# Style attention: softmax sums of all heads in one bank, one masked reciprocal per batch, moments normalised after they are moved

### Which function is being tuned?

```python
def _L1_xattn_ref(x, mask, kv, kv_mask, Wq, bq, Wk, bk, Wv, bv):
    ...
    attn = jnp.einsum('bhqd,bhdk->bhqk', q * scale, k)
    attn = jnp.where(kv_mask[:, :, None, :], attn, -jnp.inf)
    attn = jax.nn.softmax(attn, axis=-1)
    mean = jnp.einsum('bhqk,bhkd->bhqd', attn, v)
    ex2 = jnp.einsum('bhqk,bhkd->bhqd', attn, v * v)
    std = jnp.sqrt(jax.nn.relu(ex2 - mean * mean))
    ...
    xn = _masked_instance_norm(x, mask)
    out = (xn * std + mean) * mask.astype(x.dtype)
    return out
```

### What does the change do?

The sums of all 16 heads gather in `ps_d` over the whole batch: the weights are no longer 32 columns of ones but, for each group, 8 columns of ones at that group's place and zeros elsewhere. One copy, one logarithm, one exponential and one refinement per batch replace four, and the product with -1 takes the mask of positions in. The moments are copied raw by ScalarE (VectorE did it) as soon as the value matmuls are done, and moved; the reciprocals are written to DRAM, spread to the channels' layout by four DMAs, and VectorE normalises there. The masking of the output at the end goes. ScalarE's four reductions of x are spread over steps 4, 6, 7 and 8. The queue's loads of `xc` come in two halves, and its other issues are reordered. Core of the diff:

```diff
@@ sync
+                def place_recips(b):
+                    ...
+                    sp.wait_ge(recips_made, n_made)
+                    ...
+                    sp.dma_start(recip_rows, newton[:, :]).then_inc(recips_written, DMA)
+                    sp.wait_ge(recips_written, n_written)
+                    for g in range(GROUPS):
+                        row = 64 * (g % 2)
+                        src = recip_rows.rearrange("(h x) t -> h x t", h=4)[:, 8 * g:8 * g + 1, :]
+                        sp.dma_start(recip_b[row:row + 64, g // 2, :], src.to_broadcast([4, D, T])
+                                     ).then_inc(recips_placed, DMA)
...
                         for kind in range(2):
                             place_rows(b, par, 0, kind)
-                    if not (pre or first):
-                        move_moments(b - 1, 1 - par, 3)
+                    if late:
+                        place_recips(b - 1)
                     if not pre:
                         place_max(b, par, 1)
-                        move_moments(b, par, 0)
+                        move_moments(b, 0)
@@ scalar
-                def copy_den(b, g, first=False):
-                    act.wait_ge(weighed, HG * b + 2 * g + 2)
-                    if not (first and g == 0):
-                        act.wait_ge(refined, GROUPS * b + g)
+                def copy_raw(b, g, first=False):
+                    act.wait_ge(values_summed, GROUPS * b + g + 1)
+                    if not (first and g < 2):
+                        act.wait_ge(moments_moved[g % 2], MOVES * DMA * (2 * b + g // 2))
+                    nc.scalar.activation(raw[:, g % 2, :], ps_m[:, :], ACT.Copy).then_inc(raw_copied, 1)
+
+                def copy_den(b, first=False):
+                    act.wait_ge(weighed, HG * (b + 1))
+                    if not first:
+                        act.wait_ge(newton_made, b)
                     nc.scalar.activation(den[:, :], ps_d[:, :], ACT.Copy).then_inc(den_copied, 1)
...
+                        if s == 1 and late:
+                            copy_raw(b - 1, GROUPS - 1, second)
+                        if kind != "pre" and s in (5, 9, 13):
+                            copy_raw(b, (s - 5) // 4, first)
                         if kind != "pre":
-                            if s == 1 and not first:
-                                copy_den(b - 1, GROUPS - 1)
-                            if s in (5, 9, 13):
-                                copy_den(b, (s - 5) // 4, first)
                             exp_pair(b, s, 1, first)
...
+                            if s == 1:
+                                copy_den(b - 1, second)
+                            if s == 2:
+                                take_log(b - 1, second)
+                            if s == 3:
+                                rough_recip(b - 1)
+                            if s in (4, 6, 7, 8):
+                                sums(b - 1, (4, 6, 7, 8).index(s), second)
+                            if s == 9:
+                                square_mean(b - 1, second)
+                            if s == 11:
+                                root(b - 1)
@@ vector
-                def make_moments(b, g, first=False):
-                    ...
-                    nc.vector.scalar_tensor_tensor(out=moments[:, g % 2, :], in0=newton[:, :], scalar=-1.0,
-                                                   in1=raw[:, :], op0=ALU.mult, op1=ALU.mult
-                                                   ).then_inc(moments_made, 1)
+                def keep_recips(b):
+                    dve.wait_ge(refined, b + 1)
+                    dve.wait_ge(keep_b_made, b + 1)
+                    nc.vector.scalar_tensor_tensor(out=newton[:, :], in0=newton[:, :], scalar=-1.0,
+                                                   in1=keep_b[:, :], op0=ALU.mult, op1=ALU.mult
+                                                   ).then_inc(recips_made, 1)
+
+                def scale(b, l, first=False):
+                    if l == 0:
+                        for i in range(2):
+                            dve.wait_ge(moments_moved[i], 2 * MOVES * DMA * (b + 1))
+                        dve.wait_ge(recips_placed, GROUPS * DMA * (b + 1))
+                        ...
+                    nc.vector.tensor_tensor((mean, work)[l][:, :, :], (raw_mean, raw_second)[l][:, :, :],
+                                            recip_b[:, :, :], ALU.mult).then_inc(scaled, 1)
...
-                def finish(b):
-                    dve.wait_ge(shifted, b + 1)
-                    nc.vector.tensor_tensor(xf[:, :, :], xf[:, :, :],
-                                            keep_b[:, :].unsqueeze(1).to_broadcast([P, CT, T]), ALU.mult
-                                            ).then_inc(finished, 1)
...
+                        if s == 4 and late:
+                            newton_in(b - 1)
+                        if s == 5 and late:
+                            keep_recips(b - 1)
+                        if s == 8 and late:
+                            scale(b - 1, 0, second)
@@ tensor
                         if half == 0 and not (first and g == 0):
-                            pe.wait_ge(den_copied, GROUPS * b + g)
                             pe.wait_ge(raw_copied, GROUPS * b + g)
+                    if i == 0 and is_sum and hg == 0 and not first:
+                        pe.wait_ge(den_copied, b)
                     for h in range(4):
-                        lhs = ones[:, :] if is_sum else (
+                        lhs = place[:, g, :] if is_sum else (
                             vv[:, par, 2 * half + i, 4 * g + h, :, :].rearrange("p d e -> p (d e)"))
                         ins = nc.tensor.matmul((ps_m, ps_d)[is_sum][2 * D * h:2 * D * h + 2 * D, :],
                                                lhs, probs[:, hg % 2, h, i, :],
-                                               start=(half == 0 and i == 0),
-                                               stop=(half == 1 and i == 1))
+                                               start=(half == 0 and i == 0 and (g == 0 or not is_sum)),
+                                               stop=(half == 1 and i == 1 and (g == GROUPS - 1 or not is_sum)))
+                    if i == 1 and half == 1 and not is_sum:
+                        ins.then_inc(values_summed, 1)
```

More of the change, by code:

```diff
@@ L1379, in style_phase @@
         den = sb("den", [P, T])
-        raw = sb("raw", [P, T])
+        raw = sb("raw", [P, 2, T])
         rough = sb("rough", [P, T])
         newton = sb("newton", [P, T])
-        moments = sb("moments", [P, 2, T])
-        mean = sb("mean", [P, 2, CT, T])
-        second = sb("second", [P, 2, CT, T])
+        recip_b = sb("recip_b", [P, CT, T])
+        raw_mean = sb("raw_mean", [P, CT, T])
+        raw_second = sb("raw_second", [P, CT, T])
+        mean = sb("mean", [P, CT, T])
+        square = sb("square", [P, CT, T])
         xf = sb("xf", [P, CT, T])
@@ L1409, in style_phase @@
             sem(n) for n in ("ident_made", "odd_made", "ones_made", "ones_placed"))
-        xc_loaded, xc_hi_made, xc_lo_made = sem("xc_loaded"), sem("xc_hi_made"), sem("xc_lo_made")
+        xc_loaded = [sem(f"xc_loaded{i}") for i in range(2)]
+        xc_hi_made, xc_lo_made = sem("xc_hi_made"), sem("xc_lo_made")
         keep_loaded, key_made, mask_placed = sem("keep_loaded"), sem("key_made"), sem("mask_placed")
@@ L1440, in _, with load_xc @@
             def _(sp):
-                def load_xc(b):
-                    sp.dma_start(xc[:, 0, :, :], x_v[b]).then_inc(xc_loaded, DMA)
-                    sp.dma_start(xc[:, 1, :, :], c_v[b]).then_inc(xc_loaded, DMA)
+                def load_xc(b, kind):
+                    if not (isinstance(b, int) and b < 1):
+                        n_split = counted_to(sp, 2 * (b - 1) + kind + 1)
+                        sp.wait_ge(ident_made, 1)
+                        sp.wait_ge(xc_lo_made, n_split)
+                    sp.dma_start(xc[:, kind, :, :], (x_v, c_v)[kind][b]).then_inc(xc_loaded[kind], DMA)
                 def load_keep(b):
@@ L1507, in place_max, with move_moments @@
                                      ).then_inc(max_placed[half], DMA)
-                def move_moments(b, par, g):
-                    n_moments_made = counted_to(sp, GROUPS * b + g + 1)
+                def move_moments(b, g):
+                    n_raw_copied = counted_to(sp, GROUPS * b + g + 1)
+                    n_scaled = counted_to(sp, 2 * b)
                     sp.wait_ge(ident_made, 1)
-                    sp.wait_ge(moments_made, n_moments_made)
-                    for l, dst in enumerate((mean, second)):
+                    sp.wait_ge(raw_copied, n_raw_copied)
+                    if g == 0 and not (isinstance(b, int) and b < 1):
+                        sp.wait_ge(scaled, n_scaled)
+                    for l, dst in enumerate((raw_mean, raw_second)):
                         row = 64 * (g % 2)
```

(102 more changed lines are left out.)

118 lines of the change are left out of this document (59 added, 59 removed).

### What did one profiled run look like?

How to read it: one execution, slowest core, us unless ns; L and a number is a source line. 1 busy time by engine, 2 the same in 40 slices (tenths; PEclk the granted TensorE clock), 3 DMA queues, 4 the chain that set the end, 5 groups by cost and what they waited for, 6 DMA issues and landing times. The chain is left out here.

```text
span 1954.2 us, 32868 instructions
## 1 busy us (share of the span) xinstructions
PE 1637.2 (84%) x11072; PEld 1118.9 (57%) x11072; DVE 1223.8 (63%) x2391; ACT 992.9 (51%) x2099; POOL 319.8 (16%) x334
## 2 busy tenths in 40 slices
PE   5888889878888888589999999179888888888983
PEld 4777777767777777478888888033232232322310
DVE  5777777778777777632222221277787787877842
ACT  3666666656666666631111111015656565666664
POOL 3011111111111112122222221000120210202102
PEclk9999999999999999789999999569999998999987
DMA  6344444544444444421000000545455534554301
GB/s 199 70 98 102 100 98 114 158 111 126 116 116 116 115 114 125 149 81 33 33 33 32 33 22 22 154 115 115 101 142 117 139 79 127 139 123 109 100 26 45
DMA packets 137340, 192.83 MB, mean 99 GB/s; under 512 B 20252, under 2 KB 72100, under 8 KB 137220
## 3 DMA queue, kind: packets, MB, share of 16 engines
q1 hardware_dynamic: 134116, 180.79, 36.1%
q0 software_dynamic: 3104, 10.49, 1.8%
HBM read 89.56 MB, written 42.47 MB: 68 GB/s over the span
## 5 line engine op out<-in xcount | busy, mean ns | idle before, releaser
L1840 DVE TENSOR_REDUCE style_mx<-style_ps_a 128x2 f32<-128x1024 f32 x256 | 305.0, 1218 | 48.2 <-PE style_ps_a L2044 48.0
L1718 ACT ACTIVATE style_probs<-style_ps_s 128x1024 f32<-128x1024 f32 x256 | 261.3, 1021 | 133.7 <-PE style_ps_s L2068 133.6
L455 ACT ACTIVATE attn_sc<-attn_sc,attn_neg_max 128x256 f32<-128x256 f32 x512 | 254.4, 502 | 79.1 <-DVE attn_neg_max L613 77.9
L1166 DVE TENSOR_TENSOR mlp_g_lo<-mlp_g,mlp_g_hi 128x512 fp32r<-128x512 f32 x64 | 50.5, 789 | 277.1 <-POOL mlp_g_hi L1063 277.1
L613 DVE CUSTOM_DVE_ANT_0 attn_sc<-attn_sc,attn_mask_add 128x256 f32<-128x256 f32 x512 | 210.6, 467 | 18.4 <-DVE attn_sc L602 0.2
L465 ACT ACTIVATE attn_probs_t<-attn_ps_t 128x1024 f32<-128x1024 f32 x128 | 130.9, 1023 | 159.8 <-PE attn_ps_t L822 159.6
L2068 PEld LDWEIGHTS style_ps_s<-style_q_stack,style_k_stack 51*128 51x128 f32 x512 | 50.3, 193 | 282.0 <-ACT style_probs L1718 244.7
L602 DVE TENSOR_TENSOR attn_sc<-attn_ps_s,attn_mask_mul 128x1024 f32<-128x1024 f32 x128 | 155.6, 1216 | 82.6 <-PE attn_ps_s L810 60.0
L1119 ACT ACTIVATE mlp_g<-mlp_ps_h,mlp_b_col 128x256 f32<-128x256 f32 x128 | 53.8, 472 | 297.4 <-PE mlp_ps_h L1223 297.4
L2068 PE MATMUL style_ps_s<-style_q_stack,style_k_stack 51*128 51x512 f32 x512 | 135.4, 525 | 68.9 <-ACT style_probs L1718 59.1
L822 PE MATMUL attn_ps_t<-attn_ident,attn_sc 128*128 128x128 f32 x1024 | 137.6, 279 | 17.1 <-ACT attn_probs_t L465 17.0
(11 more groups left out here) (173 smaller groups left out, 3566.3 us busy)
## 6 DMA issues: line engine op xcount, KB each, us to landing
attn_q_stack<-attn_qk_hi SPq DMA_DIRECT2D x256, 64.0 KB, 2.1
style_qk_rows<-style_qk_hi SPq DMA_DIRECT2D x32, 512.0 KB, 2.8
attn_k_stack<-attn_qk_hi SPq DMA_DIRECT2D x240, 64.0 KB, 2.0
style_q_stack<-style_qk_rows SPq DMA_DIRECT2D x32, 384.0 KB, 6.5
style_k_stack<-style_qk_rows SPq DMA_DIRECT2D x32, 384.0 KB, 8.9
attn_q_stack<-attn_qk_lo SPq DMA_DIRECT2D x128, 64.0 KB, 2.0
x<-attn_x_res SPq DMA_DIRECT2D x16, 512.0 KB, 3.1
style_qk_rows<-style_qk_lo SPq DMA_DIRECT2D x32, 256.0 KB, 3.3
```

What stands on the lines that cost most here:

```text
L455: nc.scalar.activation(sc[:, u % NS, h, t, :], sc[:, u % NS, h, t, :], ACT.Exp, bias=neg_max[:, u % NS, h, t:t + 1], scale=-1.0, accum_out ...
L1718: nc.scalar.activation(probs[:, hg % 2, 2 * m:2 * m + 2, i, :], ps_s[:, :, :], ACT.Exp, scale=SCALE).then_inc(exped, 1)
L1840: nc.vector.tensor_reduce(mx[:, 2 * (m % 2) + i, m // 2 % 4::4], ps_a[:, half_of(b, key), :, :], axis=AX.X, op=ALU.max).then_inc(turn_read, 1)
```

### How long did it take before?

| | |
|---|---|
| Time, median | 1958.41 us |
| Profiled execution, its own time | 1956.02 us |
| Span of its profile | 1954.2 us, TensorE granted 0.937 of the full clock |
| PE, PEld busy | 1637.2 us (84%), 1118.9 us (57%) |
| DVE, ACT, POOL busy | 1223.8 us (63%), 992.9 us (51%), 319.8 us (16%) |
| Exponentials of the style stage, ACT | 261.3 us in 256, 1021 ns each |
| Row maxima of the style stage, DVE | 305.0 us in 256, 1218 ns each |
| Matmuls with ones (sums), PE | 142.8 us in 1024 |

### What was predicted before the run?

The prediction took a loop between ScalarE's exponentials and TensorE's rescoring to pace the style stage. Savings of 45 us over seven overlapped batches and about 3 us at the end led to 1911 us, between 1888 and 1943.

### Faster or slower?

The kernel now needs 0.59% less time.

The changed kernel takes 1946.51 us (median of eight runs, 1943.48 to 1952.93) against 1958.19 us of the kernel before beside it: a ratio of 0.9941, 95% interval 0.9923 to 0.9959. It is faster by about 12 us, where 47 us were forecast. The profiled execution took 1946.44 us, its span is 1944.7 us.

What follows compares the result with a forecast made beforehand.

Steps and rivals of the forecast that it cites:

- 6.4 us per batch: Style stage: 2.5 us for one group, 0.8 us for each other, 1.3 us reductions, about 1 us clock, minus 0.8 us copies.
- the loop of exponentials: Style stage: ScalarE's exponentials of one head pair wait for TensorE's rescoring into the same bank; 1.61 us per pair undisturbed.
- about 1 us less at half clock: Style stage: matmuls that run at half clock after a stall; claimed gain about 1 us per batch.
- three of the four groups would give little: Style stage: these groups share their step with a projection that keeps TensorE busy; 0.8 us each, 2.5 us for the other.
- slack: VectorE loses three reciprocals, copies and the moments' products, gains three small products; no time gain given.
- The sum of 45 us over the batches: Style stage: some 6.4 us saved per batch, over seven overlapped batches.
- the way to the other side: Transfer queue waits for reciprocals and their write before placing maxima; TensorE stalls some 8 us a batch, 1970 us; slower 0.05.
- a gain of 3 us there: End: last masking of 1.23 us leaves, final load comes earlier, against reciprocals written and spread by two transfers; about 3 us.

### Why was the prediction wrong?

**Main cause.** The change did give back what it takes off ScalarE, about 6 us per batch, and lost nearly all of it to a transfer that it brings in: four broadcasts of the reciprocals, 512 KB, now stand in the queue just ahead of a 32 KB write of row maxima, whose values TensorE wants back about 4 us later. With only 0.29 of the DMA engines busy at 102 GB/s, they delay the landing of that write from 1.6 us to 5.6 us (4.9 to 7.3 us over the batches); TensorE idles 3.8 us, then runs at a granted clock of 0.52 (1725 to 1731 us), and the stretch from the second exponential of step 7 to the first of step 9, of a batch's 16 steps, takes 14.0 us instead of 7.0 us (14.4 and 6.9 us on average of the six middle batches). With three of the four broadcasts left out the kernel took 1909.86 us; with the same bytes in the other layout (0.48 of the DMA engines busy in the tail instead of 0.23) 1918.85 us; as changed, 1946.51 us; before the change, 1958.19 us.

**The gain on ScalarE was right in size, another was not counted.** The prediction counted 6.4 us per batch from the copy of the sums that left the loop of exponentials, the reciprocals made once, the reductions spread over steps and about 1 us less at half clock, minus 0.8 us for new copies. The trace of the kernel before has such half clock: after TensorE idled 2.00 us (to 1722.88 us) 0.50 was granted from 1725 to 1731 us, and eight matmuls took 1.94 us instead of 1.06 us. Read between the same exponentials in both traces it is 2.2 us at step 5, 2.1 us at the reductions, 0.7 us at step 1 and 0.5 us each at steps 9 and 13, together 6.1 us. That three of the four groups would give little was right. One more gain stood in no term: step 0, where TensorE's projections waited for row maxima that stood behind other VectorE work, takes 5.6 us instead of 7.9 us on average of the six middle batches. The prediction gave VectorE slack without a price; which part of the change brings these 2.4 us, no run separates.

**The step that failed: what the new transfers cost inside the loop.** The sum of 45 us over the batches held no term for them; they appeared only as the way to the other side, at 8 us a batch, with a chance of one in twenty. Measured it is 7.1 us in the batch read above, 7.4 us on average, against 8.7 us won in the other steps. From the square root of one batch to that of the next the trace shows 79.8 us before and 78.6 us after (means of five batches: 1434.71 to 1833.66 us, and 1430.05 to 1823.25 us), a gain of 1.2 us instead of 6.4 us; with one broadcast in place of four it is 73.3 us (1432.24 to 1798.93 us), 6.5 us better than before. That this equals the forecast per batch is in part luck: in that kernel 8.5 us are won per batch, 2.2 us of them in step 0, and 2.0 us are lost again, 1.0 us in step 6 and 0.6 us in step 8.

**The mechanism named for that risk was also wrong.** The prediction saw the queue's engine held until the reciprocals were written. The trace shows the write of the maxima issued 0.28 us after the maxima were made (at most 1.1 us in any batch); it was late to land, not to be issued. With the wait left as it was and only three broadcasts gone, the stall went. With the reciprocals made two steps earlier the kernel took 1941.48 us, since their write then queued behind other transfers; only in the last batch, where none stood ahead, were the broadcasts over in time, and there the stretch took 4.9 us instead of 11.4 us with all of them kept. Issuing the maxima first let them land in 1.6 us, but then VectorE waited 6.7 us for the reciprocals in its step, TensorE behind it, and the kernel took 1956.59 us: the slow broadcasts cost their time at whichever end waits for them.

**The end was mis-sized too.** The prediction booked a gain of 3 us there. The tail from the last copy of the moments to the end grew from 26.0 to 36.2 us, because writing and spreading the reciprocals takes 10.6 us with nothing beside it, and they are started 6.0 us late: VectorE's refinement stands in its program behind the normalisation of x. So the span of 9.5 us less is 19.7 us won up to the last copy (about 6 us of it in the six middle batches together, 8 us in the last, the rest ahead of them) minus 10.2 us lost behind it. Refining first shortened the tail to 30.3 us in the trace, yet the time of that kernel did not move (1947.32 us), as its batches ended later for a reason that the runs do not show.

**Few engines.** The runs show 0.23 of the DMA engines busy at the end of the kernel, where only the broadcasts of 4 rows to 16 partitions each moved, and each of them closed by four packets of 4 bytes; laid out as 16 rows to 4 partitions each, every one is closed by sixteen, 0.48 of the engines are busy, a packet of 2 KB takes the same 84 ns, and the write of the maxima lands 3.1 us sooner. Of that write's sixteen closing packets twelve came within 1.4 us in every batch, and the others with the end of the broadcasts (5.6 us to landing in the batch read above, 1.6 us with three of them left out). In the transfers read here the closing packets are as many as the rows of the outermost dimension: 2, 4 and 16. The records do not name a packet's engine: that the late part of the write shared its engines with the broadcasts is not shown. Whether the reciprocals on another engine's queue would leave the maxima alone was not tried.

### What carries over to other kernels?

Work taken off a busy engine is worth what the trace says only if the transfers that replace it are priced as well: list what stands on the same queue between the new transfer and the next small one that somebody waits for, and give the new one its own measured time to landing. Look at the busy share of the DMA engines while a broadcast moves: here it was 0.29 with a small write waiting and 0.23 alone, and with another outermost dimension (16 rows instead of 4) the same bytes moved at 0.48. Putting the slow transfer behind the small one only moved the wait to the engine that needed the slow one; starting it earlier helped in the one batch where its own line was free; shrinking or spreading it helped in all.

### What did the runs show of the hardware?

Four broadcasts of 128 KB each, 4 rows to 16 partitions apiece, moved at 84 GB/s with 0.23 of the DMA engines busy when nothing else moved (1924 to 1929 us), each closed by four 4-byte packets; the last landed 8.4 us after the first was issued (1921.59 to 1929.98 us). Beside the write of the maxima it was 102 GB/s and 0.29. Laid out as 16 rows to 4 partitions apiece, each closed by sixteen, the same bytes moved at 156 GB/s with 0.48 busy (1893.56 to 1896.91 us) and let VectorE start 5.2 us after the first issue (1892.18 to 1897.39 us), 8.6 us in the other layout (1921.59 to 1930.17 us); the 2 KB packets took 84 ns (median) in both. A 32 KB write behind the first kind took 5.6 us to land (4.9 to 7.3 us over seven batches), behind the second 2.5 us (2.3 to 2.7 us), without them 1.6 us (1.6 to 2.0 us). After an idle stretch of TensorE of 3.8 us the granted clock averaged 0.52 from 1725 to 1731 us; in the next 6 us it was 1.00.
